# Weighed values turned by VectorE in 32x32 squares instead of TensorE transposes, and the schedule laid out anew

## What was changed

The result of the weighing is turned by VectorE's transpose, which turns each 32x32 square by itself: out of PSUM into SBUF for all four tiles (`turn_pv`), and after the division back into `oT` (`turn_o`). The TensorE transposes and the two copies are gone. With squares turned by themselves, the partitions of `oT` hold group by group instead of head by head within a row, so `w_o` is loaded in four DMAs that put its rows in that order. The division reads SBUF instead of PSUM, and that of tile 3 stands in GpSimd's list. The lists of all engines, the banks of PSUM, and the engine of some small steps are laid out anew.

```diff
-            sp.dma_start(wo_sb[:, :], w_o).then_inc(l_wo, 16)
+            for g in range(G):
+                sp.dma_start(wo_sb[g * ROWS:(g + 1) * ROWS, :], group_rows(g)).then_inc(l_wo, 16)
...
# GpSimd
-            def low_k(t): ...
+            def divide_o(t):
+                pool.wait_ge(*s_den.done(t))
+                pool.tensor_tensor(by_square(t), weighed(t)[:, :, :, 0:HD], parted(t).to_broadcast([P, J, P // ROWS, HD]),
+                                   ALU.mult).then_inc(s_odiv.of(t), 1)
...
# ScalarE: wo_mean stands earlier, Exp's table load too
-                act.wait_ge(l_wo, 16)
+                act.wait_ge(l_wo, 16 * G)
-            evac_x0(1); evac_x0(2); evac_x0(3); magnify(qw, 1); square_x(1); evac_x(0); square_x(2); evac_w(0)
-            magnify(qx, 1); magnify(qx, 2); evac_w(1); square_x(3); silu(0); wo_mean(); magnify(qx, 3); evac_x(1)
+            evac_x0(1); magnify(qw, 1); evac_x0(2); evac_x0(3); wo_mean(); square_x(1); square_x(2); evac_x(0)
+            evac_w(0); magnify(qx, 1); magnify(qx, 2); evac_w(1); square_x(3); silu(0); evac_x(1); magnify(qx, 3)
...
-            magnify(qh, 3); evac_h(1); square_a(0); load_table(1, ACT.Exp); evac_h(2); evac_qk(1); square_qk(1)
+            load_table(1, ACT.Exp); evac_w(2); evac_h(0); magnify(qh, 1); evac_x1(0); magnify(qh, 2); evac_qk(0)
...
-            evac_o(1); square_x(4); exp(12); magnify(qx, 4); square_x(5); exp(13); magnify(qx, 5); exp(14); exp(15)
-            exp(16); exp(17); exp(18); exp(19); evac_x(5); gate_tanh(4); square_x(6); gate_tanh(5); magnify(qx, 6)
-            load_table(2, ACT.Silu); evac_pv(6); evac_x(6); magnify(qh, 4); evac_o(3); silu(6); square_x(7)
+            exp(7); exp(8); exp(9); exp(10); exp(11); square_x(4); square_x(5); evac_q(3); magnify(qx, 4)
+            magnify(qx, 5); exp(12); exp(13); exp(14); gate_tanh(4); exp(15); gate_tanh(5); square_x(6); exp(16)
+            magnify(qx, 6); exp(17); exp(18); exp(19); magnify(qh, 4); load_table(2, ACT.Silu); silu(6)
...
# VectorE
-            def evac_pv(n): ...
-            def evac_o(t): ...
+            def turn_pv(t):
+                dve.wait_ge(*s_pv.done(LAST_STEP[t]))
+                dve.transpose(cols(pv_sb, t, J * P), bank(PV_BANK[t])).then_inc(s_pve.of(t), 1)
+            def turn_o(t):
+                dve.wait_ge(*s_odiv.done(t))
+                dve.transpose(cols(oT, t, D), cols(o_tok, t, D)).then_inc(s_oTe.of(t), 1)
...
-            back_x(5); evac_pv(4); evac_x(4); denominators(2); divide_o(2); dequantise(qx, 5); evac_o(2)
-            hidden(5); denominators(3); divide_o(3); round_sum(qh, 4); block_max(qh, 5); code(qh, 4)
+            turn_pv(2); denominators(2); divide_o(2); evac_x(5); turn_o(2); gated(4); hidden(4); block_max(qx, 6)
+            round_sum(qh, 4); turn_pv(3); denominators(3); code(qh, 4); turn_o(3); hidden(6); block_max(qx, 7)
...
# TensorE
-            def transpose_pv(n, *emptied): ...     # four 128x128 transposes a tile
-            def transpose_o(t, *emptied): ...      # one a tile
-            transpose_x(6); transpose_pv(6); gate(6); transpose_o(3); centre_x1(3); centre_attended(3); up(6)
-            keep_clock(1, 0); transpose_h(4); residual(4); attended(0); keep_clock(2, 0); transpose_x(7); down(4)
+            score(19, s_exp.done(16)); weigh(7); transpose_x(6, s_exp.done(17)); weigh(8); weigh(9); gate(6); up(6)
+            centre_x1(3, s_pve.done(3)); keep_clock(1, 2); centre_attended(3); keep_clock(1, 2); transpose_h(4)
+            residual(4); attended(0); down(4); keep_clock(1, 2); transpose_x(7); keep_clock(1, 1)
```

More of the change, by code:

```diff
@@ L51, in macaron_block @@
     SQUARED_LATE = ()
-    HALVED = ()
     RING = 8
[L57 to L76, removed]
+    W_BANK = (0, 7, 1)
+    WBIG_BANK = (6, 4, 2)
+    CW_BANK = (0,)
+    X0_BANK = (1, 3, 5, 0)
+    XC_BANK = (2, 2, 6, 5, 1, 2, 2, 0)
+    XBIG_BANK = (1, 1, 3, 4, 6, 7, 1, 1)
+    X_BANK = (7, 1, 4, 1, 1, 0, 7, 7)
+    G_BANK = (0, 5, 5, 1, 1, 0, 5, 6, 4, 1)
+    U_BANK = (6, 3, 4, 5, 3, 3, 7, 3, 7, 2)
+    HBIG_BANK = (6, 3, 4, 7, 1, 6, 5, 6, 4, 0)
+    H_BANK = (2, 3, 3, 6, 2, 5, 3, 0, 4, 6)
+    D_BANK = (6, 6, 0, 2, 4, 1, 2, 1)
+    P_BANK = (2, 7, 5, 0)
+    NORM_BANK = (1, 4, 1, 1)
+    K_BANK = (7, 5, 1, 4)
+    Q_BANK = (6, 4, 6, 3)
+    SCORE_BANK = (2, 6, 2, 4, 2, 4, 2, 6, 4, 2, 6, 4, 4, 2, 4, 6, 4, 6, 2, 4)
+    PV_BANK = (7, 0, 0, 0)
     with ExitStack() as ctx:
@@ L170, in macaron_block @@
         s_xcode = Signal("x_coded", "V" * 8)
-        s_xdeq = Signal("x_quantised", "GGGGGVGG")
+        s_xdeq = Signal("x_quantised", "GGGGGGVV")
         s_hmax = Signal("h_max", "V" * 10)
@@ L174, in macaron_block @@
         s_hinv = Signal("h_inverse", "V" * 10)
-        s_hdiv = Signal("h_divided", "GGGGGGVGVG")
+        s_hdiv = Signal("h_divided", "GGGGGGGGGV")
         s_hmag = Signal("h_magnified", "A" * 10)
@@ L178, in macaron_block @@
         s_hcode = Signal("h_coded", "V" * 10)
-        s_hdeq = Signal("h_quantised", "GVGVGGGGGV")
+        s_hdeq = Signal("h_quantised", "GVGVGGGGVV")
         s_wT = Signal("w_transposed", "PPP")
@@ L190, in macaron_block @@
         s_rstd = Signal("x_rstd", "G" * 8)
-        s_xrs = Signal("x_scale_back", "GGGGGVGG")
+        s_xrs = Signal("x_scale_back", "G" * 8)
         s_xT = Signal("xq_transposed", "P" * 8)
-        s_xTe = Signal("xq_evacuated", "AAAAVAAA")
+        s_xTe = Signal("xq_evacuated", "AAAAVVVA")
         s_gate = Signal("gate_ready", "P" * 10)
@@ L199, in macaron_block @@
         s_hT = Signal("h_transposed", "P" * 10)
-        s_hTe = Signal("h_evacuated", "AAAAAAAVAA")
+        s_hTe = Signal("h_evacuated", "AAAAAAAAVA")
         s_down = Signal("down_ready", "P" * 10)
-        s_x1T = Signal("x1_ready", "AVAA")
+        s_x1T = Signal("x1_ready", "AAAA")
         s_xout = Signal("out_ready", "AAAV")
@@ L222, in macaron_block @@
         s_rs = Signal("rope_sin", "GGGG")
-        s_rot = Signal("rotated", "VGVG")
+        s_rot = Signal("rotated", "VVGV")
         s_kn = Signal("k_normed", "VVVV")
         s_qn = Signal("q_normed", "VVVV")
-        s_khi = Signal("k_high", "AAVV")
+        s_khi = Signal("k_high", "AAAV")
         s_qhi = Signal("q_high", "AAVV")
-        s_klo = Signal("k_low", "VVVG")
+        s_klo = Signal("k_low", "VVVV")
         s_qlo = Signal("q_low", "VVVV")
@@ L231, in macaron_block @@
         s_qT = Signal("q_transposed", "PPPP")
-        s_kTe = Signal("kT_evacuated", "VAVV")
-        s_qTe = Signal("qT_evacuated", "AVVV")
+        s_kTe = Signal("kT_evacuated", "AAVV")
+        s_qTe = Signal("qT_evacuated", "AVVA")
         s_score = Signal("scores_ready", "P" * 20)
@@ L237, in macaron_block @@
         s_pv = Signal("weighed", "P" * 10)
-        s_pve = Signal("pv_evacuated", "V-V-V-A")
-        s_pvT = Signal("pv_transposed", "P-P-P-P")
+        s_pve = Signal("pv_evacuated", "VVVV")
         s_den = Signal("denominators", "VVVV")
-        s_odiv = Signal("o_ready", "VVVV")
-        s_oT = Signal("o_transposed", "PPPP")
-        s_oTe = Signal("oT_evacuated", "VAVA")
+        s_odiv = Signal("o_ready", "VVVG")
+        s_oTe = Signal("oT_evacuated", "VVVV")
         s_rs2 = sem("rope_sin_second")
@@ L258, in macaron_block @@
                                           PIECES[p][0] % NT * FP + (chunks(p)[-1] + 1) * P]
-        pv_heads = lambda n: range(n % 2 * (J // 2), (n % 2 + 1) * (J // 2)) if n // 2 in HALVED else range(J)
-        pv_cols = lambda ap, n: ap[:, pv_heads(n)[0] * P:(pv_heads(n)[-1] + 1) * P]
+        weighed = lambda t: cols(pv_sb, t, J * P).rearrange("p (j b c) -> p j b c", j=J, c=ROWS)
+        parted = lambda t: cols(rden, t, H).rearrange("p (j b) -> p j b", j=J).unsqueeze(3)
+        by_square = lambda t: cols(o_tok, t, D).rearrange("p (b j c) -> p j b c", b=P // ROWS, j=J)
         group_probs = lambda m, g: cols(probs, m % RING * G + g, J * P)
@@ L283, in macaron_block @@
         three_rows = lambda w: bass.AP(w.tensor, w.offset, [[P, P], [STEP_ROWS * P, FC], [1, P]])
+        group_rows = lambda g: bass.AP(w_o.tensor, w_o.offset + g * HD * D, [[G * HD * D, J], [D, HD], [1, D]])
         rows_of = lambda buf, n: cols(buf, n, FP).rearrange("p (c k) -> p c k", c=FC)
@@ L409, in _ @@
[L409 to L413, removed]
@@ L414, in _ @@
-            dequantise(qh, 5); dequantise(qh, 6); divide_blocks(qh, 7); divide_blocks(qh, 9); dequantise(qh, 7)
-            dequantise(qh, 8)
+            identity(); attention_constants(); divide_blocks(qw, 0); divide_blocks(qw, 1); root_x(0); back_x(0)
+            dequantise(qw, 0); dequantise(qx, 0); dequantise(qw, 1); root_x(1); root_x(2); back_x(1); back_x(2)
+            dequantise(qx, 1); divide_blocks(qw, 2); root_x(3); dequantise(qx, 2); back_x(3); dequantise(qx, 3)
+            divide_blocks(qh, 0); dequantise(qw, 2); dequantise(qh, 0); divide_blocks(qh, 1); divide_blocks(qh, 2)
@@ new lines, in _ @@
```

(123 more changed lines are left out.)

61 lines of the change are left out of this document (removed).

## The program it belongs to

```python
x = x + 0.5 * ffn(layernorm(x))       # (8, 512, 128); weights and activations fp4-quantised in blocks of 16
x = x + attn(layernorm(x), w_qkv, w_o)
x = x + 0.5 * ffn(layernorm(x))       # the same ffn weights, inner width 352

def attn(x, w_qkv, w_o):              # D = 128, 16 heads of 8, 4 key/value groups
    q, k, v = split(x @ w_qkv)        # q, k divided by their norms, then rope
    scores = causal(q @ k.T * 8 ** -0.5)
    return (softmax(scores) @ v) @ w_o
```

## Where the time went without the edit

| | |
|---|---|
| time, median of 3 | 72.61 us (72.57 to 73.0) |
| profiled execution | 72.52 us; span 70.8 us on the slowest core, 70.5 to 70.8 over the cores |
| granted TensorE clock | 1.000 (core 7: 0.996) |
| busy, share of the span | PE 89%, VectorE (DVE) 79%, ScalarE (ACT) 76%, GpSimd (POOL) 57% |
| chain that ended last | PE 54%, ACT 16%, DVE 10%, POOL 10%, issue 5% |
| load of `w_o`, one DMA of 64 KB | 3.4 us from issue to landing |

### Profiler output for the unedited kernel

One profiled execution on the slowest core, in us unless ns is written; L12 is line 12 of the kernel. 1 busy time (PEld: TensorE's weight loads), 2 busy tenths in 40 slices (PEclk: granted clock), 3 DMA queues, 4 the chain that ended last, 5 costly groups with the idle time before them and its releaser, 6 DMA issues.

```text
span 70.8 us, 1429 instructions; the slowest of 8 cores (70.5 to 70.8 us)
## 1 busy us (share of the span) xinstructions
PE 62.9 (89%) x401; PEld 41.1 (58%) x401; DVE 56.1 (79%) x224; ACT 54.0 (76%) x134; POOL 40.1 (57%) x85
## 2 busy tenths in 40 slices
PE   0999978998998999978889999999999999699960
PEld 0969754646776896442552584224452657598850
DVE  0158999999999998989798987574369899989910
ACT  2449868844778998999989999899988835576620
POOL 5706889975785765690997355950014409456600
PEclk9999999999999999999999999999999999999999
DMA  0668100000000000000000000000000000010021
GB/s 0 200 157 193 33 0 0 0 0 5 0 19 0 0 0 0 0 0 0 0 0 0 0 9 5 0 0 0 0 0 0 9 0 0 0 35 2 11 63 37
DMA packets 2535, 1.38 MB, mean 19 GB/s; under 512 B 352, under 2 KB 2528, under 8 KB 2528
## 3 DMA queue, kind: packets, MB, share of 16 engines
q1 hardware_dynamic: 2384, 1.23, 6.8%
q10 hardware_dynamic: 144, 0.07, 0.3%
HBM read 1.03 MB, written 0.26 MB: 18 GB/s over the span
## 4 chain that ended last, share of the span: by engine, by line
PE 54%; ACT 16%; DVE 10%; POOL 10%; issue 5%; POOLq 0%; DVEq 0%
PE psum L991 9%; ACT probs L539 9%; PE psum L933 9%; PE psum L979 4%; PE psum L834 4%; PE psum L887 4%; PE psum L896 4%; PE psum L905 4%; PE psum L941 3%; PE psum L953 2%; POOL rstd L350 2%; DVE psum L580 2%; POOL ha L337 2%; DVE wt L601 1%; DVE wt L606 1%
## 5 line engine op out<-in xcount | busy, mean ns | idle before, releaser
L539 ACT ACTIVATE probs<-psum 128x1024 f32<-128x1024 f32 x20 | 19.2, 1026 | 0.5 <-PE psum L979 0.5
L834 PE MATMUL psum<-ident 128*128 128x128 f32 x46 | 9.7, 335 | 1.9 <-POOL ident L323 1.9
L991 PE MATMUL psum<-probs,v_sb 128*32 128x512 f32 x80 | 10.0, 600 | 0.1
L834 PEld LDWEIGHTS psum<-ident 128*128 128x128 f32 x46 | 8.4, 246 | 2.6 <-POOL ident L323 1.9
L350 POOL TENSOR_TENSOR rstd<-vareps,half 128x1 f32<-128x1 f32 x8 | 4.4, 549 | 7.7 <-ACT square L486 7.7
L402 POOL TENSOR_SCALAR_AFFINE_SELECT probs<-probs 128x1024 f32<-128x1024 f32 x6 | 6.8, 1135 | 2.6 <-ACT probs L539 2.6
L343 POOL TENSOR_TENSOR hq<-ht,hscale 128x352 f32<-128x352 f32 (+1 forms) x7 | 4.7, 678 | 4.6 <-DVE ht L606 4.6
L887 PE MATMUL psum<-wT,xT 128*128 128x352 f32 (+2 forms) x20 | 6.8, 422 | 0.1
L979 PE MATMUL psum<-qT,kT 32*128 32x512 f32 x40 | 5.8, 491 | 1.1 <-DVE qT L617 0.7
L896 PE MATMUL psum<-wT,xT 128*128 128x352 f32 (+2 forms) x20 | 6.7, 415 | 0.1
L337 POOL TENSOR_TENSOR ha<-h,hinv 128x352 f32<-128x352 f32 (+2 forms) x8 | 5.4, 684 | 2.2 <-DVE hinv L590 2.1
(11 more groups left out here) (139 smaller groups left out, 164.5 us busy)
## 6 DMA issues: line engine op xcount, KB each, us to landing
out<-x_out SPq DMA_DIRECT2D x4, 64.0 KB, 1.6
wraw<-in_L_ffn_w_gate SPq DMA_DIRECT2D x1, 192.0 KB, 3.3
wraw<-in_L_ffn_w_up SPq DMA_DIRECT2D x1, 192.0 KB, 3.6
x<-x_in SPq DMA_DIRECT2D x3, 64.0 KB, 4.0
wraw<-in_L_ffn_w_down SPq DMA_DIRECT2D x1, 176.0 KB, 4.2
wqkv_sb<-in_L_attn_w_qkv SPq DMA_DIRECT2D x1, 96.0 KB, 4.0
x<-x_in ACTq DMA_DIRECT2D x1, 64.0 KB, 3.1
wo_sb<-in_L_attn_w_o SPq DMA_DIRECT2D x1, 64.0 KB, 3.4
```

The costliest lines, as they stand in the source:

```text
L539: act.activation(probs[:, at:at + PAIR * J * P], psum[:, first:first + PAIR * 512], ACT.Exp, scale=ATT_SCALE).then_inc(s_exp.of(n), 1)
L834: pe.matmul(bank(place, P), ident[:, :], ident[:, :], start=True, stop=True)
L991: ins = pe.matmul(bank(PV_BANK[t])[g * ROWS:(g + 1) * ROWS, :], cols(v_sb, kt * G + g, ROWS), group_probs(m, g), start=m == FIRST_STEP[t], ...
```

## Forecast, written ahead of the run

The prediction took ScalarE and TensorE together to bound the attention stretch, and the last tile's chain to set the end. ScalarE's 0.6 us and some 0.6 us of two trips gave 72.6 - 1.2 = 71.4 us, range 70.0 to 73.1.

## On the chip

The edit cost 4.0% of the run time.

| | before | changed |
|---|---|---|
| time, median | 72.74 us (72.57 to 73.0) | 75.67 us (75.47 to 75.76) |
| ratio, 95% interval | | 1.040 (1.036 to 1.044), slower |
| profiled execution, span of the slowest core | 72.52 us, 70.8 us | 75.76 us, 74.0 us |
| spans of the other cores | 70.5 to 70.8 us | 70.6 to 71.6 us |
| busy PE, DVE, ACT, POOL (us, slowest core) | 62.9, 56.1, 54.0, 40.1 | 63.8, 58.1, 53.5, 39.4 |

What follows compares the result with a forecast made beforehand.

Steps and rivals of the forecast that it cites:

- TensorE and ScalarE bound the attention stretch, and 0.6 us less of ScalarE comes back.: Attention stretch, 40 to 45 us: ACT busy 5.00 us, PE 4.90; ScalarE's net loss of 0.6 us of work shortens it.
- The turn out of PSUM costs what the copy cost, 0.69 us.: VectorE's turn of the weighed values out of PSUM replaces a copy of the same shape at the same price, 0.69 us.
- Two trips to TensorE less for the last tile are worth 0.6 us.: Tile 3, from weighing to `oT`: two trips to TensorE fall away, 0.33 us each, some 0.6 us at the end.
- 1.2 us in all.: Whole kernel: ScalarE's 0.6 us in attention and some 0.6 us at the end, taken off 72.6 us.
- the way to the other side: Kernel start: `w_o` in four issues lands at about 9.5 us, ScalarE stands still 0.9 us; 73.5 us if attention gains fall short.

## Afterwards

### Why the prediction was wrong

The forecast was 71.4 us (70.0 to 73.1), the measured time 75.67 us. **The main cause:** in the new order of the lists a small VectorE step, the low part of tile 2's keys, starts 0.11 us after a GpSimd mask of the exps and takes 1.11 us instead of 0.21; TensorE stands idle for 0.79 us behind it, and on one or two of the eight cores its granted clock then falls to 0.50 for some 7 us. With GpSimd made to start that mask behind the step, and nothing else changed, the kernel took 71.50 us.

Of these 4.2 us, 2.9 are the clock. In a run in which only the first reader of `w_o` was moved back, cores whose clock fell took 72.9 to 73.0 us and most others in the same executions 70.0 to 70.1. Some 0.9 us are the wait itself: from the first reader of `w_o` to the end of the span, cores at full clock took 61.0 us in the changed kernel and 60.1 to 60.2 with the mask held back. The remaining 0.4 us fit an earlier landing of `w_o` in the run with the mask held back (ScalarE went on at 9.2 to 9.7 us instead of 9.6 to 10.6). With TensorE's wait filled by useless products, and the stretched step left as it was, the kernel took 72.53 us.

- *"TensorE and ScalarE bound the attention stretch, and 0.6 us less of ScalarE comes back."* ScalarE did lose about that, 0.7 us of busy time on core 2 (54.1 to 53.4). It bought nothing there: even with both faults mended (that mask held back, and the first reader of `w_o` in its old place) the weighing of the last tile ended at 54.71 us on core 2, and at 54.67 before the change. What holds the new order there was not tried.
- *"The turn out of PSUM costs what the copy cost, 0.69 us."* It took 0.71 us on average, the small turn 0.27 to 0.31 us. "VectorE: DVE Perf Modes" in the Trainium skill (The three transpose paths) gives 311 ns for a 128x128 turn in bf16; the float32 turns of this trace come close to it, 0.27 to 0.31 us.
- *"Two trips to TensorE less for the last tile are worth 0.6 us."* From the end of the weighing to the first product with `oT` it was 2.75 us and is 1.96, so 0.8 us. The 0.33 us that were booked for each trip are the time of one turn; the first trip was four turns, 0.64 us together.
- *"1.2 us in all."* With both faults mended the kernel took 71.09 us, 1.5 us under the 72.62 us of the kernel before, measured beside it. That this is near 1.2 is luck. On core 2, where the span fell by 1.4 us, all of it comes behind the weighing of the last tile: 0.8 us up to the first product with `oT`, 0.2 from there to the transpose of the last unit's input, 0.4 behind that. The last two come with the new order of the lists, which moved for example the step ahead of that transpose from GpSimd (0.40 us) to VectorE (0.29 us); no run takes them apart.
- *"The last piece of w_o lands at 9.5 us and holds up ScalarE for 0.9 us"* (named as the way to the other side). ScalarE went on at 9.60 us after 1.12 us on the core where it landed first, and at 10.62 us after 2.15 us where it landed last. The mechanism was right, and the 9.5 us came near by two errors that cancel: the last of the four loads was issued at 6.91 us and not at 6.1, and landed 2.7 us later and not 3.4. With the first reader of `w_o` moved back alone the time fell by 0.9 us (75.67 to 74.74), and by 0.4 us with the mask held back (71.50 to 71.09). The price of that way did not add up: 72.6 us and the 1.4 us of stall and step are 74.0 us, not 73.5, and either lies above the top of the range, 73.1 us.
- **The step that failed** is the claim that only ScalarE's 0.6 us and the end's 0.6 us lie on the path. It gave the new order of all the lists the price zero, and the clock as well; the one cost besides that it named, the late `w_o`, was left out of the sum, though it came. Nothing in the forecast asked which GpSimd instruction each moved VectorE step would meet, or where TensorE's idle times would fall, though the list is full of `keep_clock` products (multiplications whose result nobody reads). The range stopped at 73.1 us for the same reason. In place of the two terms the runs showed 2.9 us of fallen clock, 0.9 us of wait and 0.9 us of late `w_o` against a gain of 1.5 us, all of it behind the end of the weighing.

The last tile from the end of its weighing, kernel before, core 2:

```profile
52.75 1.92 PE L991 MATMUL psum<-probs,v_sb 128*32 128x512 f32 x16
...
54.74 0.60 ACT L438 ACTIVATE pv_sb<-psum 128x512 f32<-128x512 f32 x1
...
55.41 0.64 PE L1000 MATMUL psum<-ident,pv_sb 128*128 128x128 f32 x4
56.09 0.26 DVE L777 RECIPROCAL rden<-psum 128x16 f32<-128x16 f32 x1
56.38 0.29 DVE L781 TENSOR_TENSOR o_tok<-psum,rden 128x128 f32<-128x128 f32 x1
...
56.73 0.33 PE L1006 MATMUL psum<-ident,o_tok 128*128 128x128 f32 x1
57.09 0.28 ACT L438 ACTIVATE oT<-psum 128x128 f32<-128x128 f32 x1 [0.78 <-PE psum L1006]
...
57.42 0.49 PE L873 MATMUL psum<-wo_centred,oT 128*128 128x128 f32 x2
...
60.96 0.33 PE L879 MATMUL psum<-ident,xq 128*128 128x128 f32 x1 [0.64 <-POOL xq L343]
```

and changed kernel, core 2:

```profile
54.17 1.95 PE L975 MATMUL psum<-probs,v_sb 128*32 128x512 f32 x16
...
56.19 0.72 DVE L630 STREAM_TRANSPOSE pv_sb<-psum 128x512 f32<-128x512 f32 x1
56.94 0.25 DVE L761 RECIPROCAL rden<-pv_sb 128x16 f32<-128x16 f32 x1
57.27 0.41 POOL L392 TENSOR_TENSOR o_tok<-pv_sb,rden 128x128 f32<-128x128 f32 x1 [0.87 <-DVE rden L761]
57.72 0.31 DVE L635 STREAM_TRANSPOSE oT<-o_tok 128x128 f32<-128x128 f32 x1
...
58.08 0.49 PE L857 MATMUL psum<-wo_centred,oT 128*128 128x128 f32 x2
```

From the first step to the first product with `oT` it was 2.68 us (54.74 to 57.42) and is 1.89 us (56.19 to 58.08). With both faults mended, core 2 (span 69.2 us, 70.6 before the change):

```profile
52.75 1.96 PE L977 MATMUL psum<-probs,v_sb 128*32 128x512 f32 x16
...
56.67 0.49 PE L859 MATMUL psum<-wo_centred,oT 128*128 128x128 f32 x2
...
59.98 0.33 PE L865 MATMUL psum<-ident,xq 128*128 128x128 f32 x1 [0.40 <-DVE xq L607]
```

The 0.90 us added to the low part of the keys look like a lock and not a slower pace: in this kernel the step ends with the mask that had started first, and the two masks keep their time (2.18 us; 2.14 with nothing beside them). In the kernel before, the low part of the queries on VectorE was first by 0.02 us and kept its 0.42 us, and the two masks took 2.40 us. "SBUF — State Buffer" in the Trainium skill (SBUF: two separate sides) says that VectorE and GpSimd share a pair of ports as "an **exclusive lock**, not a bandwidth split", also for a VectorE step with two SBUF inputs beside a GpSimd step that reads SBUF; the trace agrees, 1.11 us against 0.21.

Two things stay open. Why one core's clock falls and another's does not, at the same wait to 0.01 us, no run here shows; that it takes TensorE's idle time is shown by two runs, one that filled it and one that removed it, in each of which the clock held in every execution (ten and four). And a second meeting of the same kind, which comes from the change itself, is still in the fastest kernel: the division now reads its values from SBUF and not from PSUM, and tile 2's falls under a mask. Changed kernel, core 2:

```profile
46.70 2.14 POOL L401 TENSOR_SCALAR_AFFINE_SELECT probs<-probs 128x1024 f32<-128x1024 f32 x2
...
48.13 0.86 DVE L765 TENSOR_TENSOR o_tok<-pv_sb,rden 128x128 f32<-128x128 f32 x1
```

It takes 0.86 us, 0.29 before. What that costs at the end wasn't tried.

### What to carry to other kernels

When work moves between engines, read the new neighbours and not only the moved steps: a VectorE step with two inputs in SBUF that starts just behind a GpSimd step on SBUF can cost most of that step's length (0.9 us of a mask's 1.1 here, for two different steps), and a wait added on the engine with slack can be worth more than the change (some 3.8 us here for one wait, against 1.5). Read spans and granted clock of every core first: a time that one core of eight makes, at half clock for 7 us, is not explained by sums of busy time. And where a kernel feeds TensorE filler products to hold its clock, a new idle time is to be priced at the clock's fall (2.9 us here), not at its own length (0.8 us).

### What the runs showed of the hardware

- The clock fell after an idle time of 0.79 us behind one of 0.67 us some 2 us earlier; the kernel before has that first one too, 0.68 us, with only shorter ones behind it, and kept 0.996 or more. It read 0.50 for some 7 us although TensorE was busy for 1.00 of every 1 us from 36 to 44 us. "TensorE: Matmul & The Clock Gate" in the Trainium skill (What's actually happening) names the two levels 1.2 and 2.4 GHz, and rows of whole microseconds inside the stretch agree, 0.50 and 1.00.
- With 0.72 us in place of the 0.79, behind the same first one of 0.68 us, a core's clock fell in two of ten executions, and to 0.976 over the span in place of 0.954. What sets the two apart is not shown.
- Four DMAs of 16 KB took the queue 0.63 to 0.78 us each to issue, where one of 64 KB to the same tile took 0.43 us. The last piece landed at 9.6 us at the earliest, the whole tile at 8.1 us before, on its slowest core (4.9 and 3.4 us from the first issue). The landing differed by 1.0 us from core to core in one execution, and the spans of the cores at full clock by the same.
